# A decoder of two layers on one core: the score maximum is subtracted by an identity matmul instead of on VectorE, with new stage orders

## Chip, cores and metric

The kernel runs on one core of a Trainium2 chip. The metric is the device time in microseconds (us), the median of several executions. The engines are written as in the profile: PE is TensorE (PEld its weight loads), DVE is VectorE, ACT is ScalarE, POOL is GpSimd, SP is the engine that issues most of the transfers. PSUM is reached through eight "banks" of 128 partitions by 512 f32; two of them belong to each of four "lanes".

## What is computed

Two decoder layers over 64 sequences of 64 rows by 128 features. Layer 0: self attention (16 heads), cross attention to ctx (16 heads), causal attention (16 heads), then a mixture of 8 experts, of which 2 are taken. Layer 1: an attention whose queries, keys, values, probabilities and output are rounded to 8 bits over the range of the whole tensor (16 heads), a cross attention (8 heads), a convolution and a causal attention with rotated queries and keys (16 heads), and a mixture of 4 experts, of which 1 is taken. Cut to what the change touches, each attention is

```python
def attention(q, k, v, causal):            # per sequence and head
    s = q @ k.T / sqrt(D)                  # D = 8 (16 heads) or 16 (8 heads)
    s = where(causal, s, -inf)             # only in the causal ones
    p = exp(s - max(s, axis=-1))           # softmax
    return (p / p.sum(-1)) @ v
x = x + attention(...)                     # five such sublayers, and the rounded one
```

What is subtracted before exp is the same for all keys of a row, so it falls out of the quotient; it only has to be near the maximum.

## The kernel before, in words

The 4096 rows are 32 tiles of 128 rows (two sequences). Four tiles, one to a lane, are a group, and there are 8 groups. The work is six phases one after the other: PH_A (all of layer 0's attentions and the routing, three attentions a tile), PH_M0 (the experts), PH_Q (adds the experts' outputs, normalises, projects and rotates, and takes the ranges that the rounding needs), PH_B (the rounded attention), PH_C (cross attention, convolution, causal attention, routing; two attentions a tile), PH_M1 (the experts of layer 1). The change touches PH_A, PH_Q and PH_C.

**Order.** Within a phase each engine walks the same list of stages for each lane. The list is `TIMES` (line 157 on), written out by hand: per stage a due time for each engine that takes part. `BEAT` is the distance between lanes (17.5 in PH_A, 3.0 in PH_Q, 14.0 in PH_C, in the planner's us). `timetable` adds the lane's beats, takes the sum modulo one turn (four beats), and sorts: that is the order in which the engine runs the stages in every turn, and the quotient says how many groups late the stage is. Only the order and the lateness enter the program; the engines run in order and wait for semaphores, so the due times of two engines need not be on one clock. `run` writes the first and last turns out and puts the rest in a loop. Routing stages (`collect`, `choose`, `ranks`, `ranked`, `places`, `scatter`) run once a group, with the last lane.

**One attention.** `rows` transposes the normalised rows, `project` makes q, k and v, `own` (DVE) spreads the keys, `scores` writes two halves of the heads into the lane's two banks (in the causal ones an identity matmul in bf16, line 1034, writes the mask first, 512 columns to a bank, and the scores are added to it). `shift0` and `shift1` (DVE) take the maximum of one half (line 1313) and write scores minus maximum to SBUF (line 1315). `softmax0/1` (ACT, line 867) is exp on SBUF in place. `turn0/1` transposes the probabilities (PE, line 1059, into the same bank; ACT, line 876, copies them out), `weigh` multiplies by v (PE, line 1069) and divides (DVE, lines 1320 and 1322), `turn_o` transposes again (PE, line 1075) and `output` projects (line 1078) and adds to x.

**Routing.** `collect` (ACT, lines 824 and 825 in PH_A) copies the normalised rows to a buffer once all four lanes' last `norm` is done and the scatters of the group before have landed. `places` (DVE) works out the rows' places, and `scatter` (POOL) sends them by indirect transfers.

**PH_Q.** Per lane: SP loads three tiles, `combine` (POOL, line 738) adds them, `stats` (DVE, then POOL lines 633 and 636), `norm` (DVE), `rows` and `project` (PE, then ACT), `rope` (DVE lines 1337 and 1339, then POOL line 744), `range` (DVE, lines 1568 and 1569) takes maximum and minimum, and waits for POOL's line 744.

## Time and profile before

| what | us |
|---|---|
| median of 3 runs | 1937.98 (1934.16 to 1946.95) |
| the profiled execution's own time | 1945.82 |
| its span in the profile | 1943.9 |
| PH_A, about | 20 to 762 |
| PH_Q, about | 901 to 1032 |
| PH_B, about | 1042 to 1291 |
| PH_C, about | 1300 to 1822 |
| busy: PE, DVE, ACT, POOL | 1579.1, 1320.5, 918.6, 1030.5 |
| granted TensorE clock, mean of the span | 0.748 |

The profiled execution took 1.9 us more than its span, and 7.8 us more than the median of the runs. The granted clock is TensorE's, as a share of full speed: 1.00 is 2.4 GHz and 0.50 is 1.2 GHz, and what stands between is a stretch with some of both. Busy times are of one engine; an engine that is idle and not the bottleneck costs nothing.

### The profile page before, as it was taken

Reading aid. Unit: us, or ns where it says so; the run is one execution under the profiler, and the core shown is the slowest. Engines: PE = TensorE matmul, PEld = TensorE weight load, DVE = VectorE, ACT = ScalarE, POOL = GpSimd, SP = SyncE. Lnnn points to the kernel's source line nnn. Section 1 sums busy time; section 2 is a strip of 40 time slices with the busy share of each in tenths; the row PEclk is TensorE's granted clock in tenths of the full one; section 3 lists DMA queues with packets and bytes.
Section 4 is the critical chain, followed back from the end, with each engine's and each line's share of the span. In section 5 each row is a group of like instructions: output and inputs, shape, how many; then the busy total and the mean of one; then the engine's idle time right before and its main releaser. Section 6 shows DMA issues by size and latency. Waiting matters only on the chain.

```text
span 1943.9 us, 47584 instructions
## 1 busy us (share of the span) xinstructions
PE 1579.1 (81%) x15822; PEld 1156.7 (60%) x15822; DVE 1320.5 (68%) x3794; ACT 918.6 (47%) x2463; POOL 1030.5 (53%) x1978
## 2 busy tenths in 40 slices
PE   4998988888797984785774888858988989998498
PEld 2666656666565663664553565635656666666398
DVE  3686767676676754332556999967788787775476
ACT  3564645555454641662114777734354454443232
POOL 4454656555565644786553444413455555543476
PEclk9996978787787965897555555557689797776599
DMA  7000000000000001233210000000000000000221
GB/s 185 5 13 11 22 16 18 16 19 15 16 15 16 19 9 30 77 87 87 65 53 2 1 0 0 1 15 9 9 18 19 14 21 19 19 8 7 59 70 51
DMA packets 78882, 55.23 MB, mean 28 GB/s; under 512 B 17504, under 2 KB 74464, under 8 KB 78240
## 3 DMA queue, kind: packets, MB, share of 16 engines
q1 hardware_dynamic: 69696, 37.45, 7.3%
q0 software_dynamic: 7040, 15.56, 2.3%
q8 instruction: 99, 1.62, 0.4%
q10 hardware_dynamic: 2016, 0.35, 0.1%
q14 instruction: 31, 0.25, 0.0%
HBM read 31.45 MB, written 21.86 MB: 27 GB/s over the span
## 4 chain that ended last, share of the span: by engine, by line
PE 53%; POOL 16%; issue 12%; DVE 10%; ACT 4%; DMA 2%; SPq 1%; POOLq 0%; DVEq 0%; ACTq 0%
PE bank L1045 11%; PE bank L1069 10%; PE bank L1059 9%; PE bank L994 4%; PE bank L1138 3%; POOL scratch_out L721 3%; POOL rstd L636 3%; PE bank L1078 2%; PE bank L987 2%; PE bank L1017 2%; PE bank L1197 2%; POOL h L642 2%; PE bank L1147 2%; PE bank L1018 2%; DVE rmax L1313 1%
## 5 line engine op out<-in xcount | busy, mean ns | idle before, releaser
L633 POOL TENSOR_TENSOR veps<-mv,eps 128x1 f32<-128x1 f32 (+1 forms) x256 | 50.1, 196 | 556.2 <-DVE mv L1281 548.1
L1059 PE MATMUL bank<-ident,big 128*128 128x128 f32 x1408 | 278.2, 341 | 33.0 <-ACT big L867 30.3
L1069 PEld LDWEIGHTS bank<-vb,big 128*64 128x64 f32 x5632 | 234.9, 172 | 78.2 <-issue 45.1
L1313 DVE TENSOR_REDUCE rmax<-bank 128x8 f32<-128x512 f32 (+1 forms) x320 | 202.2, 632 | 112.0 <-PE bank L1045 110.3
L1069 PE MATMUL bank<-vb,big 128*64 128x18 f32 (+1 forms) x5632 | 256.0, 239 | 23.6 <-ACT big L876 12.7
L876 ACT ACTIVATE big<-bank 128x512 f32<-128x512 f32 (+1 forms) x384 | 209.1, 559 | 119.9 <-PE bank L1059 116.6
L1045 PE MATMUL bank<-kown,qk 32*64 32x256 f32 (+1 forms) x2560 | 233.7, 440 | 25.1 <-DVE kown L1297 6.3
L867 ACT ACTIVATE big<-big 128x512 f32<-128x512 f32 (+1 forms) x384 | 224.7, 589 | 45.6 <-DVE big L1315 40.7
L1059 PEld LDWEIGHTS bank<-ident,big 128*128 128x128 f32 x1408 | 208.3, 177 | 62.5 <-ACT big L867 46.3
L1315 DVE TENSOR_TENSOR big<-bank,rmax 128x512 f32<-128x512 f32 (+1 forms) x320 | 204.2, 638 | 11.0
L636 POOL TENSOR_TENSOR rstd<-veps,minus_half 128x1 f32<-128x1 f32 (+1 forms) x256 | 159.3, 622 | 20.1
L1045 PEld LDWEIGHTS bank<-kown,qk 32*64 32x64 f32 x2560 | 75.3, 150 | 151.6 <-PE bank L1045 93.4
L987 PE MATMUL bank<-ident,h 128*128 128x128 f32 x224 | 84.5, 378 | 81.0 <-POOL h L642 34.4
L766 POOL TENSOR_TENSOR big<-big,rmax 128x512 f32<-128x512 f32 x64 | 66.7, 1043 | 124.8 <-DVE rmax L1311 124.8
L626 POOL TENSOR_TENSOR unused_pool<-eps 128x1 f32<-128x1 f32 x396 | 77.9, 197 | 88.0 <-DVE row_idx L1417 35.8
L1138 PE MATMUL bank<-hT,qkv 128*128 128x128 f32 x864 | 118.2, 281 | 0.6 <-ACT hT L906 0.6
L697 POOL DMA_INDIRECT scratch_rows<-rows_to,row_idx x96 | 100.3, 1044 | 21.8 <-issue 21.8
L1320 DVE RECIPROCAL rinv<-bank 128x16 f32<-128x16 f32 (+1 forms) x160 | 39.2, 245 | 101.6 <-PE bank L1069 98.2
L1138 PEld LDWEIGHTS bank<-hT,qkv 128*128 128x128 f32 x864 | 107.4, 195 | 0.9 <-issue 0.8
L841 ACT ACTIVATE ctxT<-bank 128x128 f32<-128x128 f32 x64 | 17.8, 278 | 185.3 <-PE bank L1009 185.3
L642 POOL TENSOR_SCALAR h<-xres,mv,rstd 128x128 f32<-128x128 f32 x128 | 102.8, 803 | 0.0
L987 PEld LDWEIGHTS bank<-ident,h 128*128 128x128 f32 x224 | 37.0, 165 | 102.4 <-issue 61.3
(271 smaller groups left out, 3547.7 us busy)
## 6 DMA issues: line engine op xcount, KB each, us to landing
slot_rows<-scratch_rows SPq DMA_DIRECT2D x72, 65.0 KB
slot_rows<-scratch_rows SPq DMA_DIRECT2D x36, 128.5 KB
ctxin<-in_ctx SPq DMA_DIRECT2D x64, 64.0 KB, 1.9
scratch_mid<-xres SPq DMA_DIRECT2D x64, 64.0 KB, 1.6
xin<-scratch_mid SPq DMA_DIRECT2D x64, 64.0 KB, 1.8
big<-scratch_out SPq DMA_DIRECT2D x64, 64.0 KB, 1.9
w_f_w<-in_f_w SPq DMA_DIRECT2D x3, 1024.0 KB, 7.4
xin<-in_x SPq DMA_DIRECT2D x32, 64.0 KB, 2.0
```

Source lines behind the costliest of these rows:

```text
L636: nc.gpsimd.tensor_tensor(rstd[:, t, 0:n], veps[:, t, 0:n], minus_half[:, 0:n], ALU.pow)\
L642: nc.gpsimd.tensor_scalar(dst[:, t], src[:, t], mv[:, t, 0:1], rstd[:, t, c:c + 1], ALU.subtract, ALU.mult).then_inc(S["norm"][t], 1)
L697: pool.indirect_dma_start(m["rows"], bass.IndirectOffsetOnAxis(ap=row_idx[:, use, s_:s_ + 1], axis=0), rows_out0[:, use, s_] if phase == P ...
L867: nc.scalar.activation(P_(t)[:, mine], P_(t)[:, mine], ACT.Exp, scale=1.0 if quantised else float(C // heads) ** -0.5)\
L876: nc.scalar.activation(PT(t)[:, mine], (lo if n == "0" else hi)(t)[:, 0:half], ACT.Copy, bias=-MAGIC if quantised else 0.0).then_inc(S["pT ...
L987: nc.tensor.transpose(hi(t)[:, 0:P], src[:, t], ident[:, :]).then_inc(S["rows_ps"][t], 1)
L1045: last = nc.tensor.matmul(bank[2 * t + n][64 * b:64 * b + 64, cols], q[rows_, 64 * b:64 * b + 64], kown[rows_, t, 0:heads // 4, 64 * b:64 ...
L1059: last = nc.tensor.transpose(bank[2 * t + n][:, c * P:(c + 1) * P], P_(t)[:, j * P:(j + 1) * P], ident[:, :])
L1069: last = nc.tensor.matmul(lo(t)[64 * b:64 * b + 64, j * W:(j + 1) * W], PT(t)[:, j * P + 64 * b:j * P + 64 * b + 64], vb[:, b, j], start=T ...
L1138: last = nc.tensor.matmul(bank[2 * t + i // 4][:, i % 4 * P:(i % 4 + 1) * P], expert_w[:, t, i * P:(i + 1) * P], hT[:, t], start=True, sto ...
L1313: nc.vector.tensor_reduce(most, ps, AX.X, ALU.max).then_inc(S["shift"][t], 1)
L1315: nc.vector.tensor_tensor(mine, ps, most.unsqueeze(2).broadcast_to([P, hh, T]), ALU.subtract)\
```

## The change

In PH_A and PH_C (not in PH_B) DVE no longer subtracts. It writes the maximum in bf16 to a new tile `rmax_bf`. PE then adds minus the maximum to the scores in the bank: stationary is a new constant `minus_bf` (minus the identity, bf16), moving is `rmax_bf` with each value repeated 64 times, 512 columns (256 with 8 heads). For this the score matmuls leave the group of accumulation open, and only the first side starts it. exp reads the bank instead of SBUF. The semaphore `att_ps` gets two events an attention more (`low0`, `low1`), `shift` loses two. The `TIMES` of PH_A and PH_C are new throughout; in PH_Q `project`, `rope` and `range` are due later, `range` by more than a beat.

```diff
     "shift": {PH_A: seq(3, "max0", "max1"), PH_B: seq(1, "max0", "max1"), PH_C: seq(2, "max0", "max1")},
...
     PH_A: [
...
-        ("norm", 3, dict(pool=70.502)), ("base", 3, dict(pool=71.331)), ("ranks", 0, dict(pe=71.750, act=74.887)),
-        ("store", 0, dict(sp=72.331)), ("collect", 0, dict(act=73.408)), ("choose", 0, dict(dve=74.154)),
-        ("ranked", 0, dict(dve=75.388, pe=74.394)), ("places", 0, dict(dve=81.922)),
-        ("scatter", 0, dict(pool=86.023)), ("scatter", 1, dict(pool=107.868)), ("scatter", 2, dict(pool=117.436)),
-        ("scatter", 3, dict(pool=141.747))],
+        ("rows", 0, dict(pe=7.747, act=21.041)), ("shift0", 0, dict(dve=9.519, pe=13.477)),
+        ("project", 0, dict(pe=9.605, act=22.246)), ("shift1", 0, dict(dve=9.820, pe=14.317)),
+        ("scores", 0, dict(pe=10.865)), ("norm", 0, dict(pool=12.681)), ("base", 0, dict(pool=14.006)),
+        ("turn0", 0, dict(pe=18.007, act=33.493)), ("turn1", 0, dict(pe=18.319, act=33.981)),
...
+        ("places", 0, dict(dve=92.612)), ("collect", 0, dict(act=96.324)), ("scatter", 0, dict(pool=111.672)),
+        ("scatter", 1, dict(pool=131.481)), ("scatter", 2, dict(pool=136.174)), ("scatter", 3, dict(pool=148.159)),
+        ("load", 0, dict(sp=0.000)), ("store", 0, dict(sp=72.000))],
     PH_Q: [
-        ("load", 0, dict(sp=0.000)), ("combine", 0, dict(pool=2.500)), ("stats", 0, dict(dve=4.200, pool=4.900)),
+        ("load", 0, dict(sp=0.000)), ("combine", 0, dict(pool=2.900)), ("stats", 0, dict(dve=4.200, pool=5.500)),
         ("norm", 0, dict(dve=8.400)), ("rows", 0, dict(pe=9.100, act=9.500)), ("store", 0, dict(sp=13.000)),
-        ("project", 0, dict(pe=10.200, act=12.000)), ("rope", 0, dict(dve=13.000, pool=14.200)),
-        ("range", 0, dict(dve=15.800))],
+        ("project", 0, dict(pe=12.500, act=14.500)), ("rope", 0, dict(dve=15.400, pool=16.500)),
+        ("range", 0, dict(dve=20.000))],
...
+            link(nc.gpsimd.tensor_scalar(minus_bf[:, :], ident[:, :], -1.0, None, ALU.mult))
...
                     else:
-                        act.wait_ge(S["shift"][t], at("shift", use, "shifted" + n))
-                    nc.scalar.activation(P_(t)[:, mine], P_(t)[:, mine], ACT.Exp,
+                        act.wait_ge(S["att_ps"][t], at("att_ps", use, "low" + n))
+                    nc.scalar.activation(P_(t)[:, mine], P_(t)[:, mine] if quantised else
+                                         (lo if n == "0" else hi)(t)[:, 0:half], ACT.Exp,
...
-                                                        start=not aw["causal"], stop=True, skip_group_check=True)
+                                                        start=side == 0 and not aw["causal"], stop=phase == PH_B,
+                                                        skip_group_check=True)
                         last.then_inc(S["att_ps"][t], 1)
+                if name in ("shift0", "shift1"):
+
+                    n = int(name[-1])
+                    hh = heads // 2
+                    pe.wait_ge(S["shift"][t], at("shift", use, f"max{n}"))
+                    nc.tensor.matmul(bank[2 * t + n][:, 0:hh * T], minus_bf[:, :],
+                                     rmax_bf[:, t, n * hh:(n + 1) * hh].unsqueeze(2).broadcast_to([P, hh, T]),
+                                     start=False, stop=True, skip_group_check=True).then_inc(S["att_ps"][t], 1)
...
                     else:
-                        nc.vector.tensor_reduce(most, ps, AX.X, ALU.max).then_inc(S["shift"][t], 1)
-                        v.wait_ge(S["shift"][t], at("shift", use, f"max{n}"))
-                        nc.vector.tensor_tensor(mine, ps, most.unsqueeze(2).broadcast_to([P, hh, T]), ALU.subtract)\
+                        nc.vector.tensor_reduce(rmax_bf[:, t, n * hh:(n + 1) * hh], ps, AX.X, ALU.max)\
                             .then_inc(S["shift"][t], 1)
```

What the new `TIMES` say, worked out with `timetable` (a turn is 70 in PH_A and 56 in PH_C; the same lane and stage):

- PE, PH_A: behind `scores` 0 come `turn_o` 2, `project` 1 and `output` 2 of other lanes and then `shift0` 0; behind `scores` 1 come `project` 2, `turn0` 0 and `turn1` 0 and then `shift0` 1; behind `scores` 2 come `shift1` 1, `turn0` 1 and `weigh` 0 and then `shift0` 2.
- PH_A, `collect` of a group against `scatter` 3 of the group before: due at 73.4 + 52.5 = 125.9 against 141.7 + 52.5 - 70 = 124.2 before; at 148.8 against 130.7 after. `places` on DVE is followed by `weigh` 1, and on PE three short stages and two halves of `turn` now stand between that lane's `weigh` 1 and the `turn_o` that waits for DVE.
- PH_C, `collect` on ACT: due at 123.5 before and at 102.3 after; what it waits for last, `base` 2 of lane 3 on POOL, at 126.1 before and 113.1 after.
- PH_Q, in each beat: DVE ran `range` of the lane whose `rope` stands just ahead of it, and PE `rows` and `project` of the same lane; after, `range` is of the lane before, and so is `project`.
- Turns written out ahead of the loop: PH_A, ACT and DVE from 1 to 2; PH_C, POOL from 3 to 2 and ACT from 2 to 1; the others as before.

## Rows read from the trace of the kernel before

**Rows 1.** PH_A, PH_C, PH_B: length, busy PE PEld DVE ACT POOL, clock, DMA share, GB/s

```profile
170.40:614.80 444.40, 384.17 (x4510) 275.94 (x4510) 306.27 (x871) 235.79 (x596) 254.50 (x500) 0.82 0.06 17
1471.20:1710.60 239.40, 214.02 (x2182) 148.45 (x2180) 187.48 (x630) 108.26 (x311) 127.01 (x257) 0.78 0.06 18
1060.00:1275.00 215.00, 189.37 (x1824) 128.10 (x1824) 198.56 (x401) 165.74 (x399) 101.61 (x87) 0.50 0.00 1
```

**Rows 2.** Chain that ended last: the repeating gaps that mark groups (start us, us, what)

```profile
170.38 3.24 issue
...
614.80 3.33 issue
...
940.19 1.69 issue
...
1004.52 1.69 issue
...
1471.23 5.50 issue
...
1710.59 8.88 issue
```

**Rows 3.** Waits of PE in 170.4 to 614.8 (us in total, times, longest)

```profile
PE bank L1075 <- issue: 17.0, 5, 3.8
PE bank L1059 <- ACT big L867: 16.4, 5, 3.5
PE bank L1075 <- DVE o L1322: 9.7, 14, 1.6
...
PE bank L1069 <- issue: 8.1, 5, 1.9
```

**Rows 4.** Busy time in stretches of 3 us: columns as in rows 1

```profile
319.00:322.00 3.00, 0.26 (x3) 0.02 (x1) 2.59 (x14) 1.20 (x3) 2.82 (x6) 1.00 0.23 68
...
325.00:328.00 3.00, 3.00 (x30) 2.92 (x28) 1.53 (x8) 1.38 (x3) 0.53 (x2) 0.50 0.00 0
...
1554.00:1557.00 3.00, 2.30 (x25) 1.60 (x25) 2.90 (x7) 2.18 (x8) 2.70 (x7) 1.00 0.15 44
```

**Rows 5.** Chain: line 1034 at half and at full clock, and both halves of a turn

```profile
254.36 0.75 PE bank L1034 x2
...
297.16 1.02 PE bank L1059 x8
298.18 0.43 PE bank L1034 x2
```

**Rows 6.** Line 1034 by itself: duration ns min/median/max

```profile
L1034 PE MATMUL bank<-causal_bf,ident_bf x128: 376/379/634, 72.2 to 1797.3; 128*128 128x512 bf16 x128
```

**Rows 7.** Groups by line and shape, PH_A: busy us, mean ns, idle before

```profile
L1315 DVE TENSOR_TENSOR big<-bank,rmax 128x512 f32<-128x512 f32 x144 | 99.6, 692 | 4.9
L1313 DVE TENSOR_REDUCE rmax<-bank 128x8 f32<-128x512 f32 x143 | 98.1, 686 | 46.7 <-PE bank L1045 45.3 <-issue 0.3
...
L867 ACT ACTIVATE big<-big 128x512 f32<-128x512 f32 x143 | 88.5, 626 | 5.1 <-DVE big L1315 3.2
...
L876 ACT ACTIVATE big<-bank 128x512 f32<-128x512 f32 x142 | 82.3, 593 | 38.6 <-PE bank L1059 37.8
```

**Rows 8.** The subtraction in PH_C, by shape

```profile
L1315 DVE TENSOR_TENSOR big<-bank,rmax 128x512 f32<-128x512 f32 x56 | 38.7, 692 | 1.9
...
L1315 DVE TENSOR_TENSOR big<-bank,rmax 128x256 f32<-128x256 f32 x57 | 24.2, 424 | 1.9
```

**Rows 9.** Chain through one beat of PH_Q

```profile
962.87 0.73 POOL qkv L744
...
965.77 0.19 DVE mv L1281
...
966.87 0.73 POOL qkv L744
```

**Rows 10.** Busy time of each engine in PH_Q: columns as in rows 1

```profile
901.00:1032.00 131.00, 90.60 (x352) 73.44 (x352) 73.95 (x256) 17.45 (x64) 74.53 (x160) 0.53 0.22 63
```

More of the change, by code:

```diff
@@ L158 @@
     PH_A: [
-        ("load", 0, dict(sp=0.000)), ("rows", 0, dict(pe=2.000, act=8.365)),
-        ("stats", 0, dict(dve=3.495, pool=3.613)), ("project", 0, dict(pe=6.145, act=11.480)),
-        ("norm", 0, dict(pool=6.341)), ("base", 0, dict(pool=6.399)), ("scores", 0, dict(pe=7.251)),
-        ("own", 0, dict(dve=7.786)), ("turn0", 0, dict(pe=11.834, act=16.564)),
-        ("turn1", 0, dict(pe=11.950, act=17.043)), ("shift0", 0, dict(dve=12.200)), ("shift1", 0, dict(dve=13.113)),
-        ("softmax0", 0, dict(act=14.065)), ("softmax1", 0, dict(act=14.595)),
@@ L165 @@
-        ("weigh", 0, dict(pe=15.364, dve=21.329)), ("turn_o", 0, dict(pe=18.024, act=22.158)),
-        ("output", 0, dict(pe=20.134, dve=24.185)), ("stats", 1, dict(dve=24.766, pool=24.391)),
-        ("norm", 1, dict(pool=24.757)), ("rows", 1, dict(pe=25.188, act=29.057)),
-        ("project", 1, dict(pe=26.945, act=31.259)), ("scores", 1, dict(pe=28.780)), ("own", 1, dict(dve=29.924)),
-        ("turn0", 1, dict(pe=32.190, act=38.216)), ("base", 1, dict(pool=33.288)),
-        ("turn1", 1, dict(pe=34.207, act=39.198)), ("softmax0", 1, dict(act=35.029)),
@@ L171 @@
-        ("weigh", 1, dict(pe=36.025, dve=40.023)), ("shift0", 1, dict(dve=36.866)), ("shift1", 1, dict(dve=36.978)),
-        ("turn_o", 1, dict(pe=38.017, act=45.101)), ("softmax1", 1, dict(act=38.037)),
-        ("output", 1, dict(pe=41.478, dve=42.909)), ("stats", 2, dict(dve=43.748, pool=42.393)),
-        ("norm", 2, dict(pool=42.556)), ("rows", 2, dict(pe=43.444, act=46.845)),
-        ("project", 2, dict(pe=45.602, act=49.899)), ("own", 2, dict(dve=48.279)), ("scores", 2, dict(pe=49.024)),
@@ new lines @@
+        ("output", 1, dict(pe=44.811, dve=43.384)), ("stats", 2, dict(dve=43.721, pool=51.884)),
+        ("turn_o", 1, dict(pe=44.560, act=56.662)), ("rows", 2, dict(pe=48.768, act=60.386)),
+        ("softmax0", 1, dict(act=49.452)), ("own", 2, dict(dve=51.325)), ("shift0", 2, dict(dve=52.656, pe=58.495)),
+        ("project", 2, dict(pe=52.707, act=65.111)), ("softmax1", 1, dict(act=52.995)),
+        ("scores", 2, dict(pe=55.078)), ("shift1", 2, dict(dve=55.438, pe=60.081)), ("norm", 2, dict(pool=57.145)),
@@ L203 @@
     PH_C: [
-        ("load", 0, dict(sp=0.000)), ("quantise", 0, dict(dve=2.000)), ("y_rows", 0, dict(pe=23.022, act=21.845)),
-        ("y_out", 0, dict(pe=26.432, dve=23.669)), ("rows", 0, dict(pe=29.660, act=25.514)),
-        ("stats", 0, dict(dve=25.896, pool=31.370)), ("project", 0, dict(pe=30.493, act=28.298)),
-        ("own", 0, dict(dve=29.509)), ("shift0", 0, dict(dve=30.275)), ("shift1", 0, dict(dve=31.771)),
-        ("scores", 0, dict(pe=31.881)), ("norm", 0, dict(pool=32.896)), ("softmax0", 0, dict(act=34.280)),
@@ new lines @@
+        ("norm", 1, dict(pool=34.955)), ("rope", 0, dict(dve=35.177)), ("own", 1, dict(dve=35.389)),
+        ("project", 1, dict(pe=37.043, act=40.255)), ("softmax0", 1, dict(act=42.614)),
+        ("softmax1", 1, dict(act=43.145)), ("scores", 1, dict(pe=43.236)),
+        ("shift0", 1, dict(dve=43.289, pe=44.706)), ("shift1", 1, dict(dve=45.106, pe=45.409)),
+        ("turn0", 1, dict(pe=46.296, act=46.319)), ("turn1", 1, dict(pe=49.077, act=47.435)),
+        ("weigh", 1, dict(pe=55.990, dve=52.422)), ("load", 0, dict(sp=0.000)),
@@ new lines @@
+        ("turn_o", 1, dict(pe=57.856, act=54.483)), ("router_rows", 0, dict(pe=61.855, act=57.701)),
+        ("output", 1, dict(pe=58.398, dve=58.347)), ("stats", 2, dict(dve=58.971, pool=64.850)),
+        ("collect", 0, dict(act=60.268)), ("router", 0, dict(pe=63.261, dve=61.503)),
+        ("choose", 0, dict(dve=62.421)), ("norm", 2, dict(pool=65.826)), ("ranked", 0, dict(dve=67.733, pe=71.653)),
+        ("ranks", 0, dict(pe=68.858)), ("base", 2, dict(pool=71.063)), ("places", 0, dict(dve=89.719)),
@@ L224 @@
+        ("scatter", 0, dict(pool=100.252)), ("scatter", 1, dict(pool=108.093)), ("scatter", 2, dict(pool=115.590)),
+        ("scatter", 3, dict(pool=123.302))],
     PH_M1: [
```

57 lines of the change are left out of this document (31 added, 26 removed).

## The prediction

> **What bounds the kernel now.** I read the busy time by stretches first, then the waits of PE, then the chain, then single groups. The reader is to see that the phases have different limits. In steady PH_A five groups take 614.80 - 170.38 = 444.4 us, 88.9 each [rows 2]; PE is busy for 384.2 of them, 86% [rows 1]. In PH_C four groups take 1710.59 - 1471.23 = 239.4, 59.8 each [rows 2], with PE busy for 214.0 (89%) and DVE for 187.5 (78%) [rows 1]. So PE bounds both, but two things make PE slow besides its work. First the clock: 0.82 and 0.78 are mixtures of full and half speed, so PE stood at half speed for 36% of a group of PH_A (32 us) and 44% of one of PH_C (26 us). The same pair of matmuls takes 0.43 us at full and 0.75 at half clock [rows 5], a factor of 1.74, so the half clock costs 32 x (1 - 1/1.74) = 13.6 us a group in PH_A and 11 in PH_C. Second, idle time: (444.4 - 384.2) / 5 = 12.0 us a group in PH_A. Of this 25.1 / 5 = 5.0 us are two gaps that wait for no semaphore and come once a group, 16.4 / 5 = 3.3 us wait for an exp, and 9.7 / 5 = 1.9 us for DVE ahead of `turn_o` [rows 3]. Behind such a gap the clock falls: PE does nothing in 319 to 322, and by 325 the granted clock is 0.50 [rows 4]. In PH_C the fast stretches are different: in 1554 to 1557, at full clock, DVE is busy for 2.90 of 3 us and PE for 2.30 [rows 4]. There DVE is the limit.
>
> PH_Q has no full engine: PE 90.6, DVE 74.0 and POOL 74.5 of 131 us [rows 10]. Sixteen beats take 1004.52 - 940.19 = 64.3, 4.02 each [rows 2]. The chain shows why. It leaves POOL's line 744 at 963.60, goes through DVE's range, rope and stats, ends in `mv` at 965.96, and through POOL's stats comes back to line 744 at 966.87, 4.00 us after it began there [rows 9]. It is a ring: DVE stands in `range` for line 744, and line 744 stands in POOL's queue behind the stats that DVE gives only after `range`.
>
> **The change, part by part.** The sum is made against the profiled execution (1945.8), which lies 7.8 above the median of the runs.
>
> *The subtraction leaves DVE.* In PH_A 24 a group of 0.692 (three attentions, four lanes, two halves), 16.6 us; in PH_C 8 of 0.692 and 8 of 0.424, 8.9 us [rows 7, 8]. In PH_A this lies beside PE's work and gives nothing by itself. In PH_C it takes DVE from 78% to under 70% and opens the fast stretches. The maximum stays, 0.686 [rows 7], now with bf16 output; nothing shows that to cost more or less, so 0, with ends of 0.1 us either way on an engine with room.
>
> *The matmul arrives on PE.* 24 a group in PH_A of 512 columns, in PH_C 8 of 512 and 8 of 256: 256 and 64 in all. The nearest operation is line 1034: bf16, identity, 512 columns, operand repeated. In a row it costs 0.43 / 2 = 0.215 us at full and 0.75 / 2 = 0.375 at half clock [rows 5]. The longest one in the trace is 0.634 [rows 6]; that is the upper end if the repetition of single elements is slow, and 0.215 the lower, since it must still stream 512 columns. I take the pair in rows 5, being nearest in shape. For PH_A this is 5.2 us a group at full clock, 9.0 at half, and 24 x 0.27 = 6.6 at today's mixture. For PH_C 12 x 0.215 = 2.6 at full and 12 x 0.285 = 3.4 at today's mixture (a matmul of 256 columns counted half). All of it is on the path, as PE bounds.
>
> *exp reads the bank.* ACT's line 876 reads a bank in 0.593 where line 867 reads SBUF in 0.626 [rows 7]; 24 x 0.033 = 0.8 us a group less on an engine that is 53% busy [rows 1]: 0. The ends are 0.03 gained and 0.03 lost on each.
>
> *The wait in PE's queue.* The new matmul waits for DVE's maximum, and all of PE's queue waits behind it: the next projections, scores and turns, and through them ACT. From the end of `scores` the first maximum takes 0.7 us and the second 1.4 [rows 7]. In each attention the order puts three stages of other lanes between: behind `scores` 1 of them `project` and both halves of a turn, and these halves alone are 1.02 us at full clock [rows 5]. So the first is covered, if DVE is free, and the second has further stages ahead of it. I take 0. Ends: 0 and 0.7 a matmul, one maximum of another lane in front.
>
> *New orders, PH_A.* `collect` was due 1.7 after the last scatter of the group before, and is now due 18 after it. The exp queued behind `collect` on ACT is what PE waits 3.3 us a group for; I let that go wholly. `places` now has more of PE's work beside it; of the 1.9 us I leave 0.6. Together -4.6. The two gaps of 5.0 us that wait for nothing come once a group with the loop's end, and stay. What is late next is POOL: its last `norm` waits for `collect` of the group before, now with 2 to 3 of the planner's us in hand. The scatters go out further apart, each behind POOL's other stages; four a group as before, and SP's loads and stores keep their order.
>
> *New orders, PH_C.* Idle time of PE is (239.4 - 214.0) / 4 = 6.3 a group [rows 1]. With DVE out of the way I take 2.5 off. Against it: `collect` on ACT now stands ahead of what it waits for by a few us, with two turns behind it. ACT is 45% busy [rows 1], which hides it; without that cover it is about 1.7 a group, +14 in all, kept for the range.
>
> *The clock.* Fewer gaps, and more streaming on PE, should keep the clock up. Nothing of before shows how much. The ends: no change, and half clock only behind the gaps at the loop's end, some 10 us a group. I take a quarter less half-clock time: 32 to 24 in PH_A, 8 x 0.43 = 3.4 us; 26 to 20 in PH_C, 2.6 us. With it the added matmuls cost 24 x 0.26 = 6.2 and 12 x 0.27 = 3.2.
> On idle gaps the Trainium skill (page "TensorE: Matmul & The Clock Gate", section "Why this matters for your kernels") warns that a gap between bursts of matmuls sends the clock back to half; this speaks against a change that puts waits for DVE at the head of PE's queue. The trace agrees on the gap [rows 4]. The same page (section "Part 4: PE-mode transpose") says that transposes do not raise the clock as matmuls do. PH_B's rows fit it: PE is 88% busy there at 0.50 [rows 1], though that stage has few full matmuls of any kind. By the rule the new matmuls, which are no transposes, would hold the clock up, and the sum would be that of the second rival.
>
> *PH_Q.* With `range` a lane late, its wait for line 744 is for the beat before, and the ring is cut. Next come the engines themselves: PE 90.6 / 32 = 2.83 us a beat (at half clock), POOL 2.33 and DVE 2.31 [rows 10], each with gaps of a few hundredths between instructions. Lower end 2.83, upper 4.02. I take 3.2, nearer the engines, since no wait of the old ring is left. 32 x 0.82 = 26 less, and one beat more to drain, 3: -23. Ends: -35 and +3. `project` a lane later also takes ACT's copy of hT from between `rows` and `project`. SP's stages keep their order, and its loads are issued a turn ahead.
>
> *The rest.* One POOL instruction more at the start, 0.2 us, beside the weights' load: 0. PH_M0, PH_B and PH_M1 are as before. A turn more or less written out ahead of a loop changes no work.
>
> **The sum.** PH_A: +6.2 - 4.6 - 3.4 = -1.8 a group, -14 for eight. PH_C: +3.2 - 2.5 - 2.6 = -1.9, -15. PH_Q -23. Together -52: 1945.8 - 52 = 1894 for a profiled execution, and 7.8 lower, 1886, for the median.
>
> **The rivals.**
> (1) PE pays, the clock stays. PH_A +6.6 - 4.6 = +2.0, PH_C +3.4 - 2.5 = +0.9 a group, +23 for eight of each; PH_Q -23. Total 0: 1938. For it: PE is the bound and gets work. Against it: half of the half-clock time follows gaps that go.
> (2) The clock holds. Half clock only for 10 us a group: 22 x 0.43 = 9.4 less in PH_A and 16 x 0.43 = 6.9 less in PH_C. PH_A +5.6 - 4.6 - 9.4 = -8.4, PH_C +2.7 - 2.5 - 6.9 = -6.7; for eight -121, with PH_Q -144: 1794. For it: most of PH_C's and PH_A's fast stretches last tens of us without a drop. Against it: the gaps at the loop's end remain.
> (3) Slower: PE stands for DVE's maximum at the head of its queue. 320 waits; at 0.35 us each (half a maximum) +112 on my sum, -52 + 112 = +60: 1998. It decides against the change from the point where it takes back 52 and 19 more, 71 / 320 = 0.22 us a wait. For it: DVE's maximum today waits 45 us for the scores in rows 7, so it follows them at once, and DVE's order is fixed too. Against: the stages put between.
> (4) The change in PH_Q does not cut the ring (another wait, such as `combine` to `stats`, closes one of the same length): -52 + 23 = -29: 1909.
>
> **Chances.** My forecast 0.45, with its own range 1855 to 1920; (1) 0.17; (2) 0.15; (3) 0.13; (4) 0.10. A measurement of this kernel tells about 1% (19 us) from no change. Faster by over 1% (under 1918.6): nearly all of my forecast's case, (2), and most of (4), 0.68. Within 1%: (1) and the rest, 0.19. Slower: (3), 0.13. The range for 8 in 10 is 1810 to 1952: it leaves out (3) and the far half of (2), and takes in the bounds of PH_Q and the clock.
>
> **What would show it.** Right: PH_Q's beat near 3.2 us and no wait of DVE for line 744; no wait of ACT's line 824 for the scatters, and PE's 16.4 us for line 867 gone; the new matmul at 0.21 to 0.38 us; DVE busy about 200 us less; the granted clock of steady PH_A at about 0.86. Wrong: waits of PE for DVE's maximum above 0.2 us each; a new matmul of 0.6 us; a beat of 4 us; a clock of 0.82 or less in PH_A; new gaps of ACT at `collect` in PH_C that PE waits for.

## The result and the profile after

The changed kernel takes 1798.5 us in the median of 4 runs (1792.7 to 1804.6), the kernel before, run beside it, 1936.1 (1929.6 to 1946.9): a ratio of 0.929 with an interval of 0.923 to 0.934. The forecast was 1886, and its range ended at 1810. The profiled execution took 1804.6, its span 1802.8 at a mean clock of 0.830 (before: 1943.9 at 0.748).

Busy time by stretches, after, for steady PH_A, steady PH_C and PH_Q. Columns as in [rows 1]:

```profile
158.60:548.40 389.80, 362.32 (x4630) 253.70 (x4630) 224.53 (x750) 226.09 (x596) 254.47 (x501) 0.95 0.07 19
1327.60:1617.80 290.20, 262.74 (x2833) 178.54 (x2832) 195.90 (x711) 129.22 (x390) 156.92 (x321) 0.85 0.05 17
821.20:917.70 96.50, 60.14 (x352) 53.55 (x352) 77.41 (x259) 17.39 (x64) 73.99 (x160) 0.78 0.30 84
```

The chain that ended last, after. The first two marks lie five groups of PH_A apart, the last two five groups of PH_C, those between six beats of PH_Q (they answer to [rows 2]):

```profile
158.58 3.24 issue
...
548.39 3.19 issue
...
842.83 1.71 PE bank L1182 x8
...
859.61 1.71 PE bank L1182 x8
...
1327.57 3.04 DMA scratch_rows<-rows_to,row_idx
...
1617.76 2.96 DMA scratch_rows<-rows_to,row_idx
```

A group of PH_A takes (548.39 - 158.58) / 5 = 78.0 us where it took 88.9, a group of PH_C (1617.76 - 1327.57) / 5 = 58.0 where it took 59.8, a beat of PH_Q (859.61 - 842.83) / 6 = 2.80 where it took 4.02. By phase, between the same marks of the two chains, PH_A gives 80 of the span's 141 us (its eight groups alone would give 87), PH_C 25 (14 of it in its steady part) and PH_Q 35 (132.0 to 96.5, the range ending with the last `range`). The clock went from 0.82 to 0.95 in PH_A and from 0.78 to 0.85 in PH_C, although PE has 24 and 16 matmuls a group more.

Waits of PE after, in 158.6 to 548.4 (total us, times, longest), against [rows 3]:

```profile
PE bank L1022 <- issue: 16.3, 5, 3.5
...
PE bank L1089 <- DVE o L1334: 2.1, 5, 0.4
```

The wait for an exp (16.4) is gone, that for `o` fell from 9.7 to 2.1, the two gaps a group that wait for no semaphore became one (25.1 to 16.3). There is no wait for DVE's maximum. PE's idle time is (389.80 - 362.32) / 5 = 5.5 us a group where it was 12.0.

Waits of PE and of ACT after, in PH_C, 1327.6 to 1617.8:

```profile
PE bank L1073 <- ACT big L871: 16.3, 20, 2.6
PE bank L1061 <- DVE rmax_bf L1327: 5.0, 15, 0.4
...
ACT rows_to L833 <- DMA scratch_rows<-rows_to,row_idx: 13.0, 5, 2.7
```

Here one wait is new and large: ACT's `collect` stands 2.6 us a group for the scatters, the exps are queued behind it, and PE stands 3.3 us a group for them. The new matmul's wait is 1.0 a group.

Groups by line and shape after, 158.6 to 548.4 (busy us, mean ns | idle before), against [rows 7]:

```profile
L1327 DVE TENSOR_REDUCE rmax_bf<-bank 128x8 bf16<-128x512 f32 x120 | 79.0, 686 | 90.5 <-PE bank L1050 90.5
L871 ACT ACTIVATE big<-bank 128x512 f32<-128x512 f32 x121 | 69.9, 596 | 38.8 <-PE bank L1061 38.8
L1061 PE MATMUL bank<-rmax_bf,minus_bf 128*128 128x512 bf16 x120 | 46.7, 398 | 0.0
```

The new matmul by itself in the same stretch, its shortest, median and longest in ns, against [rows 6]:

```profile
L1061 PE MATMUL bank<-rmax_bf,minus_bf x120: 379/379/634, 164.9 to 546.6; 128*128 128x512 bf16 x120
```

The maximum costs the same with bf16 output (686 ns), exp from the bank 596 where it was 626. The matmul's records agree with line 1034's. Its record is longer than the room it takes in a row: 398 on average here, where two of line 1034 in a row took 430 together [rows 5].

Stretches of 3 us behind the gap at the loop's end, after, against [rows 4]:

```profile
235.00:238.00 3.00, 0.10 (x4) 0.00 (x0) 0.69 (x1) 1.05 (x3) 1.24 (x3) 0.91 0.26 71
238.00:241.00 3.00, 2.93 (x18) 2.60 (x19) 1.67 (x5) 0.73 (x3) 0.23 (x2) 0.50 0.03 5
241.00:244.00 3.00, 3.00 (x16) 1.38 (x14) 0.00 (x0) 1.72 (x4) 2.84 (x5) 0.50 0.00 0
244.00:247.00 3.00, 2.91 (x50) 1.89 (x47) 1.32 (x3) 1.19 (x3) 0.49 (x2) 0.96 0.00 0
```

The clock falls behind the gap as before, but is back within 7 us; the rest of this group runs at full clock. Not every group does. The five take 76.5, 77.3, 77.7, 81.2 and 77.1 us at 0.98, 0.96, 0.96, 0.89 and 0.96, and in the third the clock falls in mid-group:

```profile
365.00:368.00 3.00, 2.86 (x26) 1.49 (x25) 1.51 (x4) 0.83 (x3) 2.92 (x7) 0.86 0.00 0
368.00:371.00 3.00, 3.00 (x22) 1.66 (x21) 1.75 (x6) 1.73 (x6) 1.33 (x4) 0.57 0.00 0
```

Read us by us, the clock is at 1.00 up to 367 and at 0.50 from 368 to 370, and PE is busy for at least 0.91 of every us there. So a gap is not the only thing ahead of a fall.

One thing on reading what follows: the profiled executions of e6 and e7 were among the longer ones of their kernels, so their traces are read for their pattern and their times from the medians.

### The profile page after: what moved, and what is told of

It is laid out like the page before. It is cut to its first block, busy times and chain, and to the rows that moved or that the text cites. A ratio compares the mean times of both kernels' runs of the same rounds, so it can differ in the third digit from the quotient of the medians.

```text
span 1802.8 us, 47732 instructions
## 1 busy us (share of the span) xinstructions
PE 1503.4 (83%) x16142; PEld 1087.7 (60%) x16142; DVE 1125.0 (62%) x3474; ACT 892.4 (49%) x2463; POOL 1028.8 (57%) x1979
## 4 chain that ended last, share of the span: by engine, by line
PE 53%; POOL 17%; DVE 13%; issue 10%; ACT 3%; DMA 2%; SPq 1%; DVEq 0%; POOLq 0%; ACTq 0%
PE bank L1050 12%; PE bank L1073 9%; PE bank L1083 8%; PE bank L1152 4%; PE bank L999 4%; POOL rstd L640 3%; POOL scratch_out L725 3%; PE bank L1061 3%; POOL h L646 2%; PE bank L1092 2%; PE bank L1161 2%; PE bank L1022 2%; PE bank L992 2%; PE bank L1211 1%; POOL scratch_rows L701 1%
## 5 line engine op out<-in xcount | busy, mean ns | idle before, releaser
L1327 DVE TENSOR_REDUCE rmax_bf<-bank 128x8 bf16<-128x512 f32 (+1 forms) x320 | 196.1, 630 | 215.6 <-PE bank L1050 215.6
L1073 PE MATMUL bank<-ident,big 128*128 128x128 f32 x1408 | 262.5, 325 | 23.7 <-ACT big L871 21.2
L1083 PEld LDWEIGHTS bank<-vb,big 128*64 128x64 f32 x5632 | 214.5, 161 | 48.1 <-issue 28.7
L881 ACT ACTIVATE big<-bank 128x512 f32<-128x512 f32 (+1 forms) x384 | 209.6, 563 | 54.0 <-PE bank L1073 49.9
L1083 PE MATMUL bank<-vb,big 128*64 128x18 f32 (+1 forms) x5632 | 231.7, 230 | 4.3 <-ACT big L881 4.2
L1050 PE MATMUL bank<-kown,qk 32*64 32x256 f32 (+1 forms) x2560 | 216.6, 410 | 18.2 <-ACT vb L861 2.7
L871 ACT ACTIVATE big<-bank 128x512 f32<-128x512 f32 (+1 forms) x320 | 173.1, 554 | 109.3 <-PE bank L1061 108.4
L992 PE MATMUL bank<-ident,h 128*128 128x128 f32 x224 | 73.1, 326 | 83.2 <-DVE h L1567 41.8
L1061 PE MATMUL bank<-rmax_bf,minus_bf 128*128 128x512 bf16 (+1 forms) x320 | 122.8, 394 | 12.3 <-DVE rmax_bf L1327 12.2
L1050 PE MATMUL bank<-kown,qkvq 32*64 32x256 f32 x512 | 72.2, 654 | 30.5 <-ACT vb L955 25.6
L886 ACT ACTIVATE oT<-bank 128x128 f32<-128x128 f32 x64 | 17.7, 277 | 160.6 <-PE bank L1089 160.6
```

Source lines behind the costliest of these rows:

```text
L871: nc.scalar.activation(P_(t)[:, mine], P_(t)[:, mine] if quantised else (lo if n == "0" else hi)(t)[:, 0:half], ACT.Exp, scale=1.0 if quan ...
L881: nc.scalar.activation(PT(t)[:, mine], (lo if n == "0" else hi)(t)[:, 0:half], ACT.Copy, bias=-MAGIC if quantised else 0.0).then_inc(S["pT ...
L992: nc.tensor.transpose(hi(t)[:, 0:P], src[:, t], ident[:, :]).then_inc(S["rows_ps"][t], 1)
L1050: last = nc.tensor.matmul(bank[2 * t + n][64 * b:64 * b + 64, cols], q[rows_, 64 * b:64 * b + 64], kown[rows_, t, 0:heads // 4, 64 * b:64 ...
L1061: nc.tensor.matmul(bank[2 * t + n][:, 0:hh * T], minus_bf[:, :], rmax_bf[:, t, n * hh:(n + 1) * hh].unsqueeze(2).broadcast_to([P, hh, T]), ...
L1073: last = nc.tensor.transpose(bank[2 * t + n][:, c * P:(c + 1) * P], P_(t)[:, j * P:(j + 1) * P], ident[:, :])
```

## The experiments

Each ran beside the kernel before, which had medians of 1940 to 1948 us in these batches; ratios are to that, with 95% intervals. A quotient such as 446.7 / 5 is a stretch of whole groups by their number.

### The three phases one by one (e1, e2, e3)

Kernel before, with one phase's part of the change. e1:

```diff
-        ("project", 0, dict(pe=10.200, act=12.000)), ("rope", 0, dict(dve=13.000, pool=14.200)),
-        ("range", 0, dict(dve=15.800))],
+        ("project", 0, dict(pe=12.500, act=14.500)), ("rope", 0, dict(dve=15.400, pool=16.500)),
+        ("range", 0, dict(dve=20.000))],
```

> The kernel before with the changed kernel's due times of PH_Q alone. The changed profile has PH_Q in 92 us where it was 131, with 2.6 us a beat for 4.02. If the phases add up, this run is 39 us faster than before, 1897, with PH_A and PH_C as before. Rival: PH_Q's gain needs something of the other phases (a clock that PH_M0 leaves higher, another layout of the code); then it is under 25 us.

e2 has the new order and the subtraction on PE in PH_A alone, e3 in PH_C alone (both without e1's edit):

```diff
+SUB = (PH_A, )
-                if name in ("shift0", "shift1"):
+                if name in ("shift0", "shift1") and phase in SUB:
```

> PH_A alone is changed (subtraction on PE and new order); PH_C and PH_Q as before. The two traces differ by 742 - 658 = 84 us there. Adding up gives 1936 - 84 = 1852, with a group of 78 us and a granted clock of 0.95 in steady PH_A. Rival: part of it comes from what PH_Q and PH_C find; then 1870 or more.

> PH_C alone is changed. The traces differ by 522 - 496 = 26 us there: 1910. ACT's collect should stand for the scatters of the group before, 2.6 us a group, and PE for the exp behind it, 3.3 us. Rival: the gain in PH_C is larger without the rest, if PH_C's clock depends on where its groups start: 1890.

Measured: e1 1896.9 (0.969, 0.961 to 0.977), e2 1856.4 (its four runs lie between 1828.9 and 1873.3, and it has no interval), e3 1913.0 (0.983, 0.975 to 0.991); before 1948.4. So 51, 92 and 35 us, and PH_A is the largest, as expected. But that is 178 in all against 138 for the whole: the parts do not add up. The traces show where most of the excess lies. PH_C, from the first mark of its chain to the padding transfer behind the last scatter, took:

| run | PH_C | from | to | us |
|---|---|---|---|---|
| before | as before | 1306.17 | 1827.20 | 521.0 |
| e1 | as before | 1280.01 | 1785.97 | 506.0 |
| e2 | as before | 1229.82 | 1730.67 | 500.9 |
| e3 | changed | 1297.11 | 1787.58 | 490.5 |
| after | changed | 1190.09 | 1685.79 | 495.7 |

In e1 and e2 the unedited PH_C is 15 and 20 us shorter than in the profile of before. What sets it isn't known; its clock in steady groups is 0.84 and 0.81 there, before 0.78. So of the 25 us by which PH_C fell with the change, the unedited phase shows up to 20 by itself, and the change's own share in PH_C lies between 5 and 30. Steady PH_A in e2 has the clock 0.94, steady PH_C in e3 0.86:

```profile
151.20:545.20 394.00, 366.70 (x4630) 256.45 (x4630) 224.62 (x751) 226.65 (x596) 254.82 (x501) 0.94 0.06 19
```

```profile
1430.80:1720.00 289.20, 260.74 (x2832) 176.54 (x2831) 196.02 (x711) 129.28 (x390) 156.95 (x320) 0.86 0.05 17
```

### The new orders with the old subtraction, and the reverse (e4, e5)

e4 is the kernel after with DVE subtracting and no new matmul. e5 has the subtraction on PE but the orders of before in PH_A and PH_C, with the new matmuls inserted just ahead of the turns.

```diff
+SUB = ()
-                if name in ("shift0", "shift1"):
+                if name in ("shift0", "shift1") and phase in SUB:
```

> The changed kernel's orders in all three phases, but the subtraction stays on DVE and PE gets no new matmul. Theory 1, orders: the time came from the waits and the half clock behind them that the new orders remove, and the matmuls only cost, 24 x 0.22 = 5.2 us a group of PH_A; then PH_A's group is 73 to 78 us, its clock about 0.95, the whole 1750 to 1800. Theory 2, streaming: the 512 columns of each new matmul hold the clock up; without them the clock of steady PH_A falls back to about 0.82, its group to 84 us or more, the whole to 1840 or more. Theory 3, latency: the new order counts on a shift of 0.7 us instead of 1.4, so PE waits for exp here, more than 3 us a group, with the clock falling behind the waits; the whole about 1830 to 1880.

> The subtraction on PE, with the orders of before in PH_A and PH_C; each new matmul stands shortly ahead of its turn; PH_Q as changed. Theory 1, orders: collect stands for the scatters as before and PE for the exp behind it (3.3 us a group of PH_A), the clock stays near 0.82, and the new matmuls cost 6.6 us a group: PH_A 742 us or more, the whole 1895 to 1950. Theory 2, streaming: the clock of steady PH_A rises to 0.9 or more in spite of the waits, the group falls below 84 us, and the whole to 1860 or less.

Measured: e4 1986.2 (1.019, 1.013 to 1.026), e5 2046.2 (1.061, 1.049 to 1.072). As built here, either half of the change makes the whole slower, although both runs have the new order of PH_Q, which gives 35 us. e5 is slower than both of its theories said. e4 has the numbers of its theory of streaming (a group of 84 us or more, a clock near 0.82), which e13 below puts to the test. Waits of PE in e4, 170 to 620:

```profile
PE bank L1053 <- DVE kown L1317: 32.5, 19, 1.9
PE bank L1093 <- DVE o L1343: 16.3, 20, 1.1
```

In e4 the scores on PE stand for `kown`, which DVE writes behind its maxima and subtractions: 32.5 us where the kernel after has no such wait. A group of PH_A takes (652.10 - 183.98) / 5 = 93.6 us by the marks of its chain, and one of PH_C, between its scatters, (1808.08 - 1483.98) / 5 = 64.8 (after: 58.0), again with PE's longest wait for `kown` (35.6 us in five groups). PE shows no wait for an exp, which the third theory expected. Waits of PE in e5, 202.7 to 757.9:

```profile
PE bank L1072 <- ACT big L870: 41.1, 68, 1.4
PE bank L1088 <- issue: 30.4, 5, 6.4
```

In e5 the matmul stands just ahead of the turn that needs it, so PE waits for ACT's exp at 68 of 120 turns; a group takes 555.2 / 5 = 111 us and the clock is 0.73, with the same columns that the kernel after has at 0.95. The loss of e5 is all in PH_A. Its PH_C, with the old order and the subtraction on PE, is faster than that of either kernel:

```profile
1618.10:1840.00 221.90, 187.00 (x2260) 123.30 (x2258) 153.79 (x568) 106.56 (x312) 126.65 (x257) 0.99 0.06 18
```

Four groups take 55.5 us each (before 59.8, after 58.0), at a clock of 0.99. So in PH_C it is the subtraction on PE that pays, and the new order takes some of it back. e9 below shows one such place.

### Fewer and more columns on PE (e6, e10, e11)

e6 leaves out part of the subtraction: the matmul takes the first head of a half alone (64 columns), and exp's argument is scaled down by 16.

```diff
-                    nc.tensor.matmul(bank[2 * t + n][:, 0:hh * T], minus_bf[:, :],
-                                     rmax_bf[:, t, n * hh:(n + 1) * hh].unsqueeze(2).broadcast_to([P, hh, T]),
+                    nc.tensor.matmul(bank[2 * t + n][:, 0:T], minus_bf[:, :],
+                                     rmax_bf[:, t, n * hh:n * hh + 1].unsqueeze(2).broadcast_to([P, 1, T]),
```

> The changed kernel, with each new matmul cut from 512 (256) columns to 64: only the first head of each half gets its maximum subtracted, and exp's argument is scaled down by 16 so that it stays finite. Orders, waits and the number of instructions are those of the changed kernel. Theory 1, orders: the clock of steady PH_A stays at about 0.95 and PE saves 24 x (0.215 - 0.03) = 4.4 us a group of PH_A and 12 x 0.185 = 2.2 of PH_C, 53 us in all: 1745. Theory 2, streaming: the clock falls to 0.85 or less and eats it up: 1800 or more.

e10 adds to the kernel before, ahead of each half's turn in PH_A and PH_C, a matmul of 512 (256) columns whose output the turn overwrites; e11 adds the same to the kernel after.

```diff
+                        nc.tensor.matmul(bank[2 * t + n][:, 0:half], ident_bf[:, :],
+                                         causal_bf[:, :].unsqueeze(1).broadcast_to([P, half // T, T]),
+                                         start=True, stop=True, skip_group_check=True)
```

> The kernel before, with one more bf16 matmul of 512 (256) columns ahead of each half's turn, whose output the turn overwrites; it waits for what the turn waits for, so that no new wait comes in. PE gets the columns of the change, and nothing else is changed. Theory 1, orders: the clock stays at 0.82 and the columns cost 24 x 0.27 = 6.5 us a group of PH_A and 3.4 of PH_C, 80 us: 2020. Theory 2, streaming: the clock of steady PH_A rises to 0.9 or more and pays for most of them: 1900 to 1960.

> The same further matmul in the changed kernel. Its clock in PH_A is 0.95 already, so there it only costs, 24 x 0.22 = 5.2 us a group; in PH_C, at 0.85, it costs 12 x 0.23 = 2.8. Theory 1: 64 us in all, 1862. Theory 2, streaming: PH_C's clock rises to 0.92 or more and its group stays at 58: 1835 to 1845.

Measured: e6 1826.2 (0.940, 0.929 to 0.950), e10 1899.2 (0.978, 0.972 to 0.983), e11 1824.5 (0.939, 0.933 to 0.945). The kernel before gets faster by 44 us when PE is given work for nothing, about what the theory of streaming said (1900 to 1960). Its stretches in e10, PH_A and PH_C:

```profile
165.20:609.80 444.60, 386.47 (x4648) 275.46 (x4648) 308.42 (x874) 238.16 (x601) 256.93 (x502) 0.89 0.06 17
1400.00:1700.00 300.00, 266.62 (x2973) 183.74 (x2969) 245.07 (x829) 144.14 (x411) 166.78 (x337) 0.89 0.06 18
```

PH_A keeps its length (444.6 for five groups, before 444.4) with the clock at 0.89 instead of 0.82: the columns pay for themselves there and no more. PH_C gains: its scatters come every 54.0 us (1504.49, then 1612.48 two groups later, in POOL's timeline of e10) where a group took 59.8 (58 to 59 in the unedited PH_C of e1 and e2), and the clock is 0.89 instead of 0.78.

```profile
1504.49 1.10 POOL L697 DMA_INDIRECT scratch_rows<-rows_to,row_idx  x1 [0.49 <-issue]
...
1612.48 1.10 POOL L697 DMA_INDIRECT scratch_rows<-rows_to,row_idx  x1 [0.49 <-issue]
```

At full clock the columns take 0.215 us for each 512 [rows 5], so 24 x 0.215 = 5.2 us a group in PH_A and 12 x 0.215 = 2.6 in PH_C, 62 us in all. The kernel after took 26 more with them (e11): (567.20 - 158.17) / 5 - 78.0 = 3.8 us a group there, and nothing in PH_C, (1639.40 - 1348.85) / 5 = 58.1:

```profile
158.17 4.26 issue
...
567.20 3.13 issue
...
1348.85 4.51 DMA scratch_rows<-rows_to,row_idx
...
1639.40 2.74 DMA scratch_rows<-rows_to,row_idx
```

e11 is below both of its expectations, and PH_C's clock didn't rise (0.86 after 0.85). So the same columns that raise the clock in the old order do nothing for it in the new one.

e6 lies 28 us above the kernel after, though PE streams fewer columns; the two were timed in different batches, and the intervals of their ratios (0.923 to 0.934 and 0.929 to 0.950) overlap. What can be said is that the 53 us which fewer columns alone should have saved did not come. Neither theory fits: the time is that of streaming, the clock that of orders. Stretches of e6:

```profile
160.30:251.20 90.90, 84.28 (x926) 59.31 (x926) 45.29 (x150) 45.28 (x120) 50.98 (x101) 0.76 0.06 17
251.20:552.50 301.30, 269.53 (x3708) 193.37 (x3704) 179.34 (x600) 181.09 (x477) 203.46 (x401) 0.97 0.07 19
```

Four groups take 75.3 us each, 2.7 less than after where 4.4 was expected. But the group ahead of them takes 90.9 with PE at half clock for 48% of it, so that the five together take 392.2, as long as after (389.8). In that group the clock is at 0.50 from 166 to 196, behind the gap at the loop's end, with PE busy for at least 2.91 of each 3 us, and it falls once more between 223 and 225, where the longest idle time of PE is 0.59 us. What makes such a group isn't settled.

### The place of `collect` (e7, e8, e9)

```diff
 e7, kernel before, PH_A:
-        ("store", 0, dict(sp=72.331)), ("collect", 0, dict(act=73.408)), ("choose", 0, dict(dve=74.154)),
+        ("store", 0, dict(sp=72.331)), ("collect", 0, dict(act=80.000)), ("choose", 0, dict(dve=74.154)),
 e8, kernel after, PH_A:
-        ("places", 0, dict(dve=92.612)), ("collect", 0, dict(act=96.324)), ("scatter", 0, dict(pool=111.672)),
+        ("places", 0, dict(dve=92.612)), ("collect", 0, dict(act=84.000)), ("scatter", 0, dict(pool=111.672)),
 e9, kernel after, PH_C:
-        ("collect", 0, dict(act=60.268)), ("router", 0, dict(pe=63.261, dve=61.503)),
+        ("collect", 0, dict(act=68.000)), ("router", 0, dict(pe=63.261, dve=61.503)),
```

> The kernel before, with collect of PH_A due at 80.0 on ACT instead of 73.4, so that it stands 8 of the planner's us behind the last scatter of the group before instead of 1.7. If the wait and the half clock behind it are what the new order saves: ACT's line 824 waits for no scatter, PE's wait of 3.3 us a group for exp goes, and some 9 us of half clock with it (4 us): 5 to 7 us a group, 40 to 55 in all, 1885. Rival: the wait only moves to the next one (DVE's places, which waits for collect); then within 10 us of before.

> The changed kernel, with collect of PH_A due at 84.0 on ACT instead of 96.3, so that it stands close ahead of the landing of the last scatter of the group before. If that wait carries the clock: line 828 or 829 waits 2 to 3 us a group, the clock behind it falls, and a group of PH_A takes 4 to 7 us more: 1830 to 1855. Rival: ACT has the room (it is 58% busy), PE does not wait, and the time stays within 8 us of 1798.

> The changed kernel with collect of PH_C due at 68.0 on ACT instead of 60.3, behind the two turns of its beat. In the changed trace ACT's line 833 waits 2.6 us a group for the last scatter of the group before, PE waits 3.3 us for the exp behind it, and the clock is at half for some 15 us after. If that is what keeps steady PH_C at 58 us and 0.85: the wait goes, the clock reaches 0.93 or more, a group takes 51 to 54 us, and the whole 1750 to 1770. Rival: POOL or the route's chain is the next limit at once, the group stays at 57 us, the whole 1790 or more.

Measured: e7 1913.5 (0.987, 0.982 to 0.992), e8 1834.8 (0.952, 0.942 to 0.961), e9 1752.0 (0.902, 0.897 to 0.907). So one due time of PH_A is worth 31 us in the kernel before (40 to 55 were expected) and 36 in the kernel after; e8 and e9 came out as their first theories said, and e9 beats both kernels. The wait in question, as it stood in the kernel before, 170.4 to 614.8:

```profile
ACT rows_to L824 <- DMA scratch_rows<-rows_to,row_idx: 12.2, 5, 2.6
```

In e8 it is back, 158.4 to 571.1, and a group takes 412.7 / 5 = 82.5:

```profile
ACT rows_to L828 <- DMA scratch_rows<-rows_to,row_idx: 18.5, 5, 3.9
...
PE bank L1073 <- ACT big L871: 14.3, 5, 3.1
```

In e9 the wait of PH_C is gone. PE's waits in e9, 1300 to 1600:

```profile
PE bank L1061 <- DVE rmax_bf L1327: 7.3, 22, 0.4
PE bank L1073 <- ACT big L871: 4.6, 18, 0.3
```

The same stretch by busy time:

```profile
1300.00:1600.00 300.00, 276.68 (x3368) 185.57 (x3370) 229.82 (x843) 151.82 (x463) 188.78 (x383) 0.98 0.06 20
```

Two scatters of e9, five groups apart, in POOL's timeline:

```profile
1313.65 1.20 POOL L701 DMA_INDIRECT scratch_rows<-rows_to,row_idx  x1 [0.18 <-issue]
...
1566.08 1.10 POOL L701 DMA_INDIRECT scratch_rows<-rows_to,row_idx  x1 [0.16 <-issue]
```

PE's wait of 3.3 us a group went to 4.6 x 50.5 / 300 = 0.8, and the group from 58.0 to (1566.08 - 1313.65) / 5 = 50.5, three times as much. All idle time of PE fell by less, from 5.5 to 23.3 x 50.5 / 300 = 3.9. The rest is the clock, 0.98 for 0.85: half clock for 2.0 us a group instead of 17.4, worth 15.4 x 0.43 = 6.6. The two make 8.2, the group shows 7.5. So a gap costs its own length and the half clock behind it. How much the second is differs from place to place. In e8 2.9 us of wait cost 4.5 a group, at a clock of 0.93 for 0.95. In e7 the wait of 3.3 us for the exp is gone, and a group takes 85.1 for 88.9, 3.8 less: PE's idle time fell by 3.7, and the clock (0.81) gave nothing back.

### What DVE's load and PE's columns each do (e12, e13, e14)

e12 is the kernel after with a reduction of zeros on DVE behind each maximum, into a tile that nobody reads. It costs DVE (292.99 - 224.53) / 5 = 13.7 us a group of PH_A, a little less than the subtraction's 16.6, and no exp waits for its result. The reduction behind the first maximum does stand ahead of the second one.

```diff
+                        zz = zeros[:, 0:T].unsqueeze(1).broadcast_to([P, hh, T])
+                        nc.vector.tensor_reduce(junk[:, t, n * hh:(n + 1) * hh], zz, AX.X, ALU.max)
```

> The changed kernel, with DVE made to reduce 512 (256) zeros behind each maximum, about 0.69 us, into a tile that nobody reads: DVE's queue is as long again as with the subtraction, but exp and PE do not wait for it. Queue theory: in the run with the new orders and the subtraction on DVE, PE waited 1.7 us a lane for the spread keys (own), which stand behind the subtractions in DVE's queue; then the same waits are seen here, and the time is within 40 us of that run's 1986. Latency theory: it was the longer way from scores to exp; then this run stays below 1850.

e13 is e4 with e10's matmul, e14 is the kernel before with both e7's due time and e10's matmul.

> The kernel of e4 (orders of after, subtraction on DVE) with the idle matmul of e10 ahead of each half's turn, so that PE streams the columns that the new matmul would, at a place where they wait for nothing new. Theory 'columns': the loss of e4 against after is mostly that PE streams less and so has the lower clock; then the clock of steady PH_A rises from 0.81 to 0.90 or more and the time falls from 1986 to 1870 or below. Theory 'chain': the loss of e4 is DVE's extra 0.7 us a half, ahead of which PE stands; then PE still waits some 30 us in five groups for kown, and the time stays at 1940 or above, even if the clock goes up by a few hundredths.

> The kernel before with both edits that helped it alone: collect of PH_A due at 80 (e7: 1913, group of PH_A 85.1 at clock 0.81) and the idle matmul (e10: 1899, group of PH_A 88.8 at clock 0.89). If the clock needs both fewer gaps and more columns, steady PH_A goes above 0.92 and its group to 82 or less, the time to 1850 or below. If each gives only its own, the group stays near 85 (e10's PH_A gave nothing) and the time near 1870 to 1885.

Measured: e12 1901.4 (0.981, 0.974 to 0.988), e13 1973.0 (1.019, 1.012 to 1.026), e14 1903.1 (0.983, 0.976 to 0.990). DVE's load alone takes back 103 of the 138 us. That lies between the two theories, neither within 40 us of 1986 nor below 1850. Busy time in e12, 173.3 to 620.0:

```profile
173.30:620.00 446.70, 399.21 (x4632) 271.27 (x4630) 292.99 (x870) 227.97 (x595) 255.13 (x500) 0.87 0.06 16
```

PE's waits in e12 in the same stretch:

```profile
PE bank L1051 <- DVE kown L1314: 17.2, 20, 0.9
```

A group of PH_A takes 446.7 / 5 = 89.3, as long as before. PE's idle time is 9.5 a group (after 5.5), 3.4 of it for `kown`, and the clock falls to 0.87. In e13 PE still waits 36.2 us for `kown` in 170 to 620, a group takes (555.51 - 179.75) / 4 = 93.9 (e4: 93.6), though the clock rose from 0.81 to 0.87. Its wait, and its stretch by busy time:

```profile
PE bank L1053 <- DVE kown L1320: 36.2, 19, 1.9
```

```profile
170.00:620.00 450.00, 381.69 (x4447) 260.96 (x4445) 291.37 (x830) 225.40 (x573) 244.22 (x481) 0.87 0.05 16
```

So the theory of the chain holds for e4: its loss is DVE's extra time, for which PE stands, and not missing columns. Of the 188 us between e4 and the kernel after the columns give 13 by the medians, and nothing by the ratios. e12, the load in the queue alone (a little smaller than the subtraction), shows 11.3 of e4's 15.6 us a group in PH_A, but only (1716.82 - 1419.84) / 5 - 58.0 = 1.4 of 6.8 in PH_C. So in PH_A most of the loss is the load in DVE's queue; the rest, and most of it in PH_C, is not covered by that, and the longer way from the scores to exp, which only e4 has, is what is left to explain it. No run shows that by itself. e14 came out beside both of its expectations: a group of PH_A takes (612.28 - 257.06) / 4 = 88.8, as in e10, and the 3.8 us that `collect` gave in e7 (five groups in 425.4 us, 85.1 each, at 0.81) are not seen on top. The two edits don't add up in the old order, and the clock of PH_A didn't go above 0.87 there. Why they don't stays open. The chain's marks of e14 and the stretch of e7:

```profile
257.06 2.42 issue
...
612.28 2.42 issue
```

```profile
170.60:596.00 425.40, 383.61 (x4498) 272.68 (x4498) 305.05 (x867) 234.58 (x595) 254.34 (x500) 0.81 0.06 17
```

## Why the prediction was wrong

- **The direction and most of the mechanisms** were right: PE bounds both phases, the new matmul costs what line 1034 does, PE waits for the maximum for next to nothing (0 in PH_A, 1.0 us a group in PH_C), PH_Q's ring is cut (DVE waited 49.4 us in all for line 744's output there before, and no longer does after), and the wait for the exp in PH_A went, with most of that for `o`.
- **The step that failed is the clock's**, "I take a quarter less half-clock time". With 0.95 in 78.0 us PE was at half clock for 7.8 us a group where it had been 32 (forecast 24). At 0.43 for each this is 10.4 us a group, not 3.4: 7 more, 56 on eight groups. The matmuls then cost 24 x 0.23 = 5.5 rather than 6.2. In PH_C the term was 3.7 (26 to 17.4 us of half clock), not 2.6. My second rival, by which the half clock stays only behind the gaps at the loop's end, is the nearest: its 10 us a group are 7.8 in PH_A. It had a chance of 0.15. That its time, 1794, lies beside 1798.5 is luck in part. In PH_C it had 10 us of half clock and -6.7 a group, where 17.4 and -1.8 were measured, and too little in PH_A (-8.4 for -10.9) and PH_Q (-23 for -35) made up for it. On the cause: columns raise the clock when nothing else is changed (e10), and so did taking away a wait in PH_C (e9), though not in PH_A of the old order (e7), while load on DVE lowers it (e12), and the columns in a place where PE waits for them don't hold it (e5, 0.73). How much of PH_A's rise from 0.82 to 0.95 belongs to which can't be split: e10 gives 0.07 of it by columns alone on the old order.
- **"In PH_A this lies beside PE's work and gives nothing by itself"** was wrong of the subtraction leaving DVE, once the new order is there. DVE was busy 69% of PH_A, and in the kernel before PE shows no wait for `kown` in the stretch of [rows 3]; in the new order PE's scores come to wait for `kown`, which stands in DVE's queue. With the load back (e12) a group is 11.3 us longer, as much as the change had gained (10.9). What the subtraction's leaving gives in PH_A in the old order isn't known, since e5 adds its own waits. My reading went by the busy share, where it should have gone by the order of DVE's queue.
- **New orders, PH_A**: idle time fell by 6.5 us a group where I said 4.6. The exp's 3.3 and most of 1.9 went as said; I had let the gaps at the loop's end stay at 5.0, and they are 3.3. The sum closes: -6.5 - 10.4 + 5.5 = -11.4, with -10.9 measured.
- **New orders, PH_C**: "ACT is 45% busy [rows 1], which hides it" was wrong. `collect` isn't hidden: ACT stands 2.6 us a group and PE 3.3. Idle time fell by 6.3 - 5.5 = 0.8, not 2.5, and I had put the price without cover at 1.7 a group, 14 us in all. e9 shows 7.5 a group in steady PH_C and 46 us in all, since I had left the half clock behind the gap out of it. PH_C's sum came out near, 1.8 a group for 1.9, by two errors that cancel, idle time (0.8 for 2.5) and clock (3.7 for 2.6, with cheaper matmuls). By e5 the order was a loss there and the subtraction the gain; and since the unedited phase moved by up to 20 us, a difference of 1.8 a group is hardly clear of that.
- **PH_Q**: the mechanism held, the size was off. The beat is 2.80, under my lower end of 2.83, which was PE's work at half clock; PE's clock rose from 0.53 to 0.78 there, and DVE and POOL, busy for 77 and 74 of 96.5 us, now have the most work. The phase gave -35 instead of -23, which is the lower end that I had stated.
- **The range** ended at 1810 and had left out "the far half" of the second rival. In a kernel in which the clock reacts to every term, terms don't fall independently, and the range has to hold their common end. On that the Trainium skill (page "TensorE: Matmul & The Clock Gate", section "Why this matters for your kernels") warned of gaps; the trace agrees on the gaps [rows 4], but by the runs the warning spoke for this change and not against it, since it took away more idle time than it added (12.0 to 5.5 us a group of PH_A).

## What to carry to other kernels

Where PE's granted clock is a mixture, price a gap on PE at its own length and the half clock behind it: here 2.5 us of wait were worth 7.5 in one place (e9), but 2.9 were worth 4.5 (e8) and 3.3 no more than 3.8 (e7) in others, so the second part has to be measured. An engine's busy share doesn't say whether its work is free; look at what stands behind that work in its queue and who waits for it (`kown`), and test by adding a load of that size. In PH_A a subtraction on PE and an order that gives it room belong together: over the whole kernel each alone lost 2 to 6% here, both together won 7%. It isn't so everywhere: in PH_C the subtraction did better with the old order (e5, 55.5 us a group) than with the new one (58.0), and best with one due time of the new one moved (e9, 50.5). So test each phase by itself, and look at unedited phases too before adding gains up.
